# Shared logarithms and exponentials for the norms of query and key units in an attention and feed-forward kernel

## What was changed

21 of the units (query pairs 5 to 7 of block 1, all of blocks 2 and 3, keys of blocks 2 and 3) form seven batches of 2, 2, 2, 3, 4, 4 and 4. The ones matrix of ss is shifted for each unit (`blkz`), so that the sums of unit j land in partitions 32j to 32j+31 of one PSUM bank, accumulated over the batch. One Ln and one Exp then serve the batch, and a product with a selection matrix (`sel`, stage bc) spreads each unit's row over 128 partitions in PSUM, where mul reads it. The raw units wait in `qb` (8 buffers) instead of `qf` (2). The buffers lie where W1q and W2q will be, so the pieces of W1 are quantized in another order. The schedule of the units changes with it; the diff is cut to its core.

```diff
+BATCHES = [[("q", 1, 5), ("q", 1, 6)], [("q", 1, 7), ("k", 2)], [("q", 2, 0), ("q", 2, 1)],
+           [("q", 2, 2), ("q", 2, 3), ("q", 2, 4)], [("q", 2, 5), ("q", 2, 6), ("q", 2, 7), ("k", 3)],
+           [("q", 3, p) for p in range(4)], [("q", 3, p) for p in range(4, 8)]]
+INB = {key: (n, j) for n, keys in enumerate(BATCHES) for j, key in enumerate(keys)}
...
+def put_batch(n, l0):
+
+    keys = BATCHES[n]
+    m = len(keys)
+    for j, key in enumerate(keys):
+        for k, (c0, c1) in enumerate(((0, 2), (2, 3), (3, 5), (5, 6), (6, 8))):
+            put(1, l0 + 6 * j + k, *key, c0, c1)
+        put(1, l0 + 6 * j + 5, "qf", key)
+    L = l0 + 6 * (m - 1) + 5
+    for j, key in enumerate(keys):
+        put(1, L + 1 - (m - 1 - j), "sq", key)
+        put(1, L + 4 - (m - 1 - j), "ss", key)
+        put(1, L + 7 + j, "bc", key)
+        put(1, L + 8 + j, "mul", key)
+    put(1, L + 5, "lnb", n)
+    put(1, L + 6, "exb", n)
...
-put_chunk(1, 38, ("k", 2))
-put_values(1, 44, 2)
-for _p in range(NP):
-    put_chunk(1, 47 + 6 * _p, ("q", 2, _p))
+put_values(1, 56, 2)
+for _n, _l in enumerate((20, 32, 44, 59, 77, 101, 125)):
+    put_batch(_n, _l)
...
-put_chunk(2, 31, ("k", 3))
-for _p in range(NP):
-    put_chunk(2, 37 + 6 * _p + (1 if _p >= 6 else 0), ("q", 3, _p))
...
+    r2a = r2.enter_context(nc.sbuf_tensor("r2a", [128, 4, 2048], FP8))
+    sq2 = r2.enter_context(nc.sbuf_tensor("sq2", [128, 2, 512], F32R))
+    rsl = r2.enter_context(nc.sbuf_tensor("rsl", [128, 512], F32))
+    rsr = r2.enter_context(nc.sbuf_tensor("rsr", [128, 512], F32R))
+    qb = r2.enter_context(nc.sbuf_tensor("qb", [128, 8, 512], F32))
+    r2b = r2.enter_context(nc.sbuf_tensor("r2b", [128, 30, 1024], FP8))
+    sel = r2.enter_context(nc.sbuf_tensor("sel", [128, 4, 128], F32R))
...
+                if key in INB:
+                    n, j = INB[key]
+                    if j == 0:
+                        work_wait(pe, ("ssb", n))
+                        pe.wait_ge(s_mkz, 3)
+                    pe.wait_ge(s_sqp, SQP[key] + 1)
+                    pe.matmul(bank(s), blkz[:, 96 - 32 * j:224 - 32 * j], sq2[:, BIDX[key] % 2, :], start=(j == 0),
+                              stop=(j == len(BATCHES[n]) - 1)).then_inc(s_ss, 1)
+                    return
...
+            elif kind == "bc":
+                n, j = INB[s[1]]
+                work_wait(pe, s)
+                pe.wait_ge(s_bex, n + 1)
+                pe.matmul(bank(s), sel[:, j, :], rsr[:], start=True, stop=True).then_inc(s_bc, 1)
...
+            if t == 8:
+                ve.wait_ge(s_qmul, NB * NP)
+                ve.wait_ge(s_khs, NB)
...
-                dst = W1q[:, t % 8, (t // 8) * 1024:(t // 8 + 1) * 1024]
+                dst = W1q[:, t // 4, (t % 4) * 1024:(t % 4 + 1) * 1024]
...
+                if key in INB:
+                    m = BIDX[key]
+                    if m == 0:
+                        ve.wait_ge(s_wgp, len(WGP))
+                    if m >= 8:
+                        wait_mul(ve, BUNITS[m - 8])
+                    ve.tensor_copy(qb[:, m % 8, :], bank(key)).then_inc(s_qf, 1)
...
+            elif kind == "mkz":
+                ve.wait_ge(s_blkr, 1)
+                ve.wait_ge(s_id, 16)
+                ve.tensor_scalar(blkz[:, 0:224], cfr[:, 0:224], 0.0, None, ALU.mult).then_inc(s_mkz, 1)
+                ve.tensor_copy(sel[:].rearrange("p j (e m) -> p (j e) m", e=2),
+                               ident[:].rearrange("p (g s) -> p g s", s=16)[:, :, 0:1]
+                               .broadcast_to([128, 8, 64])).then_inc(s_mkz, 1)
+                ve.wait_ge(s_mkz, 1)
+                ve.tensor_copy(blkz[:, 96:128].rearrange("p (e s) -> p e s", e=2),
+                               blk.rearrange("p (e s) -> p e s", e=2)[:, :, 0:16]).then_inc(s_mkz, 1)
...
+                if key in INB:
+                    m = BIDX[key]
+                    ve.wait_ge(s_bc, m + 1)
+                    if key[0] == "k":
+                        ve.wait_ge(s_s8, 1)
+                        ve.scalar_tensor_tensor(khsT[:, key[1] * BW:(key[1] + 1) * BW], qb[:, m % 8, :],
+                                                s8col[:, 0:1], bank(("bc", key)), ALU.mult,
+                                                ALU.mult).then_inc(s_khs, 1)
+                    else:
+                        b, p = key[1], key[2]
+                        ve.tensor_tensor(QO[:, p, b * BW:(b + 1) * BW], qb[:, m % 8, :], bank(("bc", key)),
+                                         ALU.mult).then_inc(s_qmul, 1)
+                    return
+                ve.wait_ge(s_urs, LIDX[key] + 1)
...
+            elif kind == "lnb":
+                n = s[1]
+                ac.wait_ge(s_ss, UIDX[BATCHES[n][-1]] + 1)
+                if n > 0:
+                    ac.wait_ge(s_bex, n)
+                ac.activation(rsl[:], pw[:, WBANK["ssb", n], :], AF.Ln, bias=tiny[:, 0:1]).then_inc(s_bln, 1)
+            elif kind == "exb":
+                n = s[1]
+                ac.wait_ge(s_bln, n + 1)
+                if n > 0:
+                    ac.wait_ge(s_bc, BIDX[BATCHES[n - 1][-1]] + 1)
+                ac.activation(rsr[:], rsl[:], AF.Exp, scale=-0.5).then_inc(s_bex, 1)
...
+                if s[1] in INB:
+                    m = BIDX[s[1]]
+                    if m >= 2:
+                        gp.wait_ge(s_ss, UIDX[BUNITS[m - 2]] + 1)
+                    else:
+                        gp.wait_ge(s_wgp, len(WGP))
+                    gp.tensor_tensor(sq2[:, m % 2, :], qb[:, m % 8, :], qb[:, m % 8, :], ALU.mult).then_inc(s_sqp, 1)
...
-            src = W1r[t // 8][t % 8] if t < 32 else W2r[t - 32 if u < 64 else w2row(t - 32)]
+            src = W1r[t % 4][t // 4] if t < 32 else W2r[t - 32 if u < 64 else w2row(t - 32)]
```

More of the change, by code:

```diff
@@ L152 @@
 put_ln(1, 4, 2, 3)
-for _p in range(2, NP):
+put(0, 14, "mkz")
+for _p in range(2, 5):
     put_chunk(1, 6 * _p - 10, ("q", 1, _p))
-put_chunk(1, 38, ("k", 2))
-put_values(1, 44, 2)
-for _p in range(NP):
-    put_chunk(1, 47 + 6 * _p, ("q", 2, _p))
+put_values(1, 56, 2)
+for _n, _l in enumerate((20, 32, 44, 59, 77, 101, 125)):
+    put_batch(_n, _l)
 put_ln(2, 0, 3, 2)
-put_chunk(2, 31, ("k", 3))
-for _p in range(NP):
-    put_chunk(2, 37 + 6 * _p + (1 if _p >= 6 else 0), ("q", 3, _p))
 for _k in range(4):
@@ L225, in w2job @@
     return 2 * (fc % 16) + fc // 16
-UNITS = [s[1] for s in ORDER if s[0] == "ss"]
+UNITS = [("k", 0)] + [s[:-2] for s in ORDER if s[0] in ("k", "q") and s[-1] == 8]
 UIDX = {key: n for n, key in enumerate(UNITS)}
 NU = len(UNITS)
-for _k in ("sq", "ln", "ex", "mul"):
-    assert [s[1] for s in ORDER if s[0] == _k] == UNITS
-assert [("k", 0)] + [s[:-2] for s in ORDER if s[0] in ("k", "q") and s[-1] == 8] == UNITS
+for _k in ("sq", "ss", "mul"):
+    assert [s[1] for s in ORDER if s[0] == _k] == UNITS, _k
+LONE = [key for key in UNITS if key not in INB]
+LIDX = {key: n for n, key in enumerate(LONE)}
+BUNITS = [key for key in UNITS if key in INB]
+BIDX = {key: n for n, key in enumerate(BUNITS)}
+assert BUNITS == [key for keys in BATCHES for key in keys]
+for _k in ("ln", "ex"):
+    assert [s[1] for s in ORDER if s[0] == _k] == LONE
+for _k in ("lnb", "exb"):
+    assert [s[1] for s in ORDER if s[0] == _k] == list(range(len(BATCHES)))
+assert [s[1] for s in ORDER if s[0] == "bc"] == BUNITS
 COPIES = [s[1] for s in ORDER if s[0] == "qf"]
@@ L245 @@
 for _s in ORDER:
-    if _s[0] in ("g2", "cm", "ss"):
+    if _s[0] == "ss" and _s[1] in INB:
+        _key = ("ssb", INB[_s[1]][0])
+    elif _s[0] in ("g2", "cm", "ss", "bc"):
         _key = _s
@@ L255 @@
         continue
-    if _key[0] == "ss" and _key[1] not in EARLY:
+    if _key[0] == "ss" and _key[1] not in EARLY and _key[1] not in INB:
         WBANK[_key] = WBANK[_key[1]]
@@ L263 @@
     _last[_i] = _key
-    if _key[0] in ("k", "q"):
+    if _key[0] == "ssb":
+        _free[_i] = SLOT["lnb", _key[1]]
+    elif _key[0] == "bc":
+        _free[_i] = SLOT["mul", _key[1]]
+    elif _key in INB:
+        _free[_i] = SLOT["qf", _key]
+    elif _key[0] in ("k", "q"):
         _free[_i] = SLOT["mul" if _key in DIRECT else "qf" if _key in EARLY else "ln", _key]
@@ L355, in build_program @@
     rec = sb("rec", [128, 2, 4], F32)
+    blkz = sb("blkz", [128, 224], F32R)
     pabs = sb("pabs", [128, 64], F32)
@@ L386, in build_program @@
     wkv32 = r2.enter_context(nc.sbuf_tensor("wkv32", [128, 2, ND, 64], F32))
+    r2.close()
+    r2 = contextlib.ExitStack()
+    r2a = r2.enter_context(nc.sbuf_tensor("r2a", [128, 4, 2048], FP8))
[5 more added lines that the diff above has]
+    sel = r2.enter_context(nc.sbuf_tensor("sel", [128, 4, 128], F32R))
     r2.close()
@@ L455, in build_program @@
     s_uln = sem("s_uln")
+    s_mkz = sem("s_mkz")
+    s_bln = sem("s_bln")
+    s_bex = sem("s_bex")
+    s_bc = sem("s_bc")
     s_urs = sem("s_urs")
@@ L499, in bank @@
     def bank(key):
+        if key[0] == "ss" and key[1] in INB:
+            key = ("ssb", INB[key[1]][0])
         if key in WBANK:
```

(36 more changed lines are left out.)

## The computation

```python
xn = layernorm(x)                      # x: 8 x 2048 x 1024
k, v = xn @ Wkv                        # one key/value head of 64
q = layer_norm(xn, gamma) @ Wq         # 16 heads of 64
q = l2norm(q) * q_scale ; k = l2norm([null_k, k]) * k_scale
attn = softmax(mask(q @ k.T * 8)) ; o = attn @ [null_v, v]     # causal, first 64 rows free
y = x + o @ Wout + relu(xn @ sign3(W1).T + b1) @ sign3(W2).T + b2   # sign3: round(W/mean|W|) in -1..1
```

## Baseline

| what | value |
|---|---|
| median of three runs | 883.32 us (881.15 to 910.17) |
| profiled execution, its own time | 882.15 us |
| span in the profile, slowest core | 880.4 us (cores 872.0 to 880.4) |
| PE busy, whole span | 792.1 us (90%) |
| ScalarE busy | 454.7 us (52%) |
| VectorE busy | 478.6 us (54%) |
| GpSimd busy | 294.2 us (33%) |
| chain that ended last | PE 65%, DVE 11%, issue 8%, ACT 7%, DMA 6% |

### Its profile

One profiled execution on the slowest core, in us unless ns is written; L12 is line 12 of the kernel. 1 busy time (PEld: TensorE's weight loads), 2 busy tenths in 40 slices (PEclk: granted clock), 3 DMA queues, 4 the chain that ended last, 5 costly groups with the idle time before them and its releaser, 6 DMA issues.

```text
span 880.4 us, 17702 instructions; the slowest of 8 cores (872.0 to 880.4 us)
## 1 busy us (share of the span) xinstructions
PE 792.1 (90%) x6096; PEld 394.7 (45%) x6096; DVE 478.6 (54%) x587; ACT 454.7 (52%) x556; POOL 294.2 (33%) x276
## 2 busy tenths in 40 slices
PE   2776879889998899999998399999999999999998
PEld 2443445445454455555443144444444444444443
DVE  5776786787778476576799973200261004400252
ACT  3566978989999999999432110144102440034300
POOL 2654344424345111211898153400242004410051
PEclk9999999999999899999999699999999999999999
DMA  8818989798557966646856655500145002520031
GB/s 253 269 30 169 211 219 260 252 205 235 193 198 159 223 208 170 214 149 187 207 157 186 183 144 144 138 7 0 22 126 140 1 1 48 144 95 1 1 91 54
DMA packets 65445, 125.30 MB, mean 142 GB/s; under 512 B 33616, under 2 KB 34128, under 8 KB 65360
## 3 DMA queue, kind: packets, MB, share of 16 engines
q1 hardware_dynamic: 59952, 108.54, 43.8%
q0 software_dynamic: 4832, 15.27, 8.7%
q10 hardware_dynamic: 576, 0.35, 0.2%
HBM read 102.20 MB, written 16.78 MB: 135 GB/s over the span
## 4 chain that ended last, share of the span: by engine, by line
PE 65%; DVE 11%; issue 8%; ACT 7%; DMA 6%; SPq 2%; POOL 1%; DVEq 0%; ACTq 0%; POOLq 0%
PE ps L750 20%; PE pw L737 11%; PE pav L737 8%; PE ps L690 6%; ACT attnT L1148 5%; PE pw L664 5%; PE pav L710 5%; PE pw L637 4%; DVE atmp L855 3%; DVE W2q L861 3%; DMA Wqb<-Wout 2%; PE pw L780 2%; PE pav L780 2%; SPq L1324 1%; DMA xr_sb<-x 1%
## 5 line engine op out<-in xcount | busy, mean ns | idle before, releaser
L1148 ACT ACTIVATE attnT<-ps,negC 128x1024 bf16<-128x1024 f32 (+1 forms) x320 | 305.9, 1013 | 30.0 <-PE ps L690 28.8
L1177 ACT ACTIVATE h_sb<-ps,b1s,hsc 128x512 f16<-128x512 f32 x128 | 99.2, 777 | 308.3 <-PE ps L750 289.1
L750 PE MATMUL ps<-xnT,W1q 128*128 128x512 bf16 x1024 | 225.9, 382 | 14.1 <-ACT h_sb L1177 14.1
L750 PEld LDWEIGHTS ps<-xnT,W1q 128*128 128x128 fp8e4 x1024 | 100.7, 99 | 137.0 <-issue 18.1
L1227 POOL TENSOR_TENSOR attnT<-attnT,od_mask 128x256 bf16<-128x256 bf16 x128 | 93.0, 736 | 198.9 <-ACT attnT L1148 196.7
L690 PE MATMUL ps<-QO,khsT 64*128 64x512 bf16 (+3 forms) x640 | 116.9, 360 | 22.7 <-ACT attnT L1148 14.9
L710 PEld LDWEIGHTS pav<-vones,attnT 128*128 128x128 bf16 x2176 | 101.5, 99 | 71.0 <-issue 28.6
L710 PE MATMUL pav<-vones,attnT 128*128 128x65 bf16 x2176 | 117.2, 196 | 7.6 <-DVE o_sb L986 5.3
L1014 DVE TENSOR_TENSOR S<-h_sb 128x1024 f16<-128x1024 f16 x14 | 15.9, 1134 | 162.0 <-ACT h_sb L1177 161.7
L637 PE MATMUL pw<-xnT,Wqb 128*128 128x512 bf16 x248 | 78.0, 395 | 7.5 <-ACT rs L1135 3.1
L1258 POOL TENSOR_TENSOR stg<-stg,utmp 128x512 f32<-128x512 f32 x7 | 8.8, 1264 | 221.5 <-DVE utmp L1057 221.5
(11 more groups left out here) (134 smaller groups left out, 776.8 us busy)
## 6 DMA issues: line engine op xcount, KB each, us to landing
stg<-W1T SPq DMA_DIRECT2D x64, 512.0 KB, 5.7
stg<-W2T SPq DMA_DIRECT2D x64, 512.0 KB, 4.9
ypart<-xw SPq DMA_DIRECT2D x32, 256.0 KB, 5.0
stg<-ypart SPq DMA_DIRECT2D x16, 512.0 KB, 4.0
stg<-x POOLq DMA_DIRECT2D x16, 512.0 KB, 7.4
y<-stg SPq DMA_DIRECT2D x15, 512.0 KB, 2.9
xr_sb<-x SPq DMA_DIRECT2D x8, 512.0 KB, 11.2
wq<-Wq SPq DMA_DIRECT2D x8, 512.0 KB, 13.2
```

Source lines behind the costliest of these rows:

```text
L750: mm = pe.matmul(ps[:, k % 4, :], W1q[:, c, fc * 128:(fc + 1) * 128], xnT[:, c, g * BW:(g + 1) * BW], start=(c == 0), stop=(c == ND - 1))
L1148: ac.activation(attnT[:, st % 6, :, j0:512], ps[:, 2 * (st % 2):2 * (st % 2) + 2, 0:512 - j0], AF.Exp, bias=negC[:, 0:1]).then_inc(s_exp, 1)
L1177: ac.activation(h_sb[:, fc, :], ps[:, (g * NF + n) % 4, :], AF.Relu, bias=b1s[:, fc:fc + 1], scale=hsc[:, 0:1]).then_inc(s_h, 1)
```

## On the chip

New time over old: 1.0092, so slower.

The changed kernel takes 890.16 us (median of six runs, 886.44 to 894.43) against 882.62 us for the kernel before in the same sessions. The ratio is 1.0092 with a 95% interval from 1.0058 to 1.0126: slower by 0.9%. The profiled execution took 891.26 us; its cores span 877.6 to 889.7 us, before 872.0 to 880.4 us. The first excerpt is the page's slices of the kernel after (core 4), to be held against those of before.

A forecast was written before the change was run, and what follows sets the result against it. Attention was taken as bound by ScalarE, with the limit moving to PE: 17.5 us of PE idle less 6.5 us of products leaves 11 us, a third gained, so 883.3 less 3.7 gives 879.6 us, range 872 to 888.

The forecast's parts named there:

- The limit in the stretch: Attention steps 52 to 191, about 130 to 285 us: ScalarE tighter (141.9 of 150 us busy), PE close behind (132.5).
- The 16 us of relief: ScalarE in attention: logarithms and exponentials go from 42 to 14; 28 fewer at 0.57 us each are 16 us.
- The 6.5 us of new products: PE in attention: 21 added spreading products at 0.31 us each, 6.5 us in all.
- idle time treated as one pool: PE, 150 to 300 us: 17.5 us idle less 6.5 leaves 11 us; a third comes back, 3.7 us.
- The clock: PE in attention: a lower clock named among what keeps part of the 11 us idle from being gained; no own size.
- The strongest other side: PE waits at each batch's first spreading product, ScalarE not the limit: about 897, more likely near 888 us; no own chance.
- Behind attention: After attention, the chain through W2's quantization on VectorE moves forward with the attention steps, so the 3.7 us reaches the end.

## Review

### Why the prediction was wrong

The prediction was 879.6 us, a gain of 3.7 us; the kernel took 890.16 us, 0.9% more than before.

**The main cause of the measured 0.9%** is where the change put the tail of a batch, the sums, spreading products and multiplications in neighbouring slots. With the same instructions in other slots (in the batches of three and four the sums later and the spreading products every second slot, in one batch of two the second spreading product two slots later), the kernel took 881.01 us, ratio 1.0013 instead of 1.0092. TensorE's standing before these products fell from 8.7 to 1.8 us in the mean of the cores, and its time at half clock in steps 64 to 192 from 11.9 to 5.3 us.

**The limit in the stretch.** The prediction took ScalarE as the tighter engine and TensorE as close behind. The order was right: with the logarithms and exponentials of the 21 units cut to 64 columns and nothing else changed, the kernel took 875.2 us, ratio 0.9938. TensorE was less close than its busy share said: in that run it did 137.7 us of work in the 150 us in which it had done 132.5 us. The stretch was placed at about 130 to 285 us; step 52 begins at 118.6 us in the mean of the cores and step 192 at 283.0 us.

**The 16 us of relief.** 28 instructions of 0.57 us are gone as predicted; ScalarE's busy time in the span fell from 454.7 to 442.6 us. That is 12.1 us and not 16. Time in which two records overlap is counted once, and an exponential that stands alone overlaps with none, which takes a part of the difference (307.0 us for the 320 of them, before 305.9 us).

**The 6.5 us of new products.** The prediction subtracted 21 times 0.31 us from TensorE's idle time. That was TensorE's time and not the kernel's. The same number of products added to the kernel before, with no wait of their own, cost nothing that can be told apart (ratio 1.0009, interval 0.9991 to 1.0027). Cut from 512 to 64 columns in the kernel after, the spreading products gave back 2.5 us, within the noise of the two.

**The step that failed: idle time treated as one pool.** The prediction took TensorE's idle time of 17.5 us, subtracted the products and let a third of the rest come back, 3.7 us. That supposes that each product finds its inputs ready. The new places do not grant that. A unit's sum used to stand four slots behind the copy it depends on; a batch puts two to four squares, sums, spreading products and multiplications into neighbouring slots, each of which needs the one before it, and a PSUM bank or buffer that an operation of VectorE or GpSimd frees. Whenever that engine is late (3.85 us for a weight tile, the output of a pair, a square of 2.02 us), TensorE, which works in order, stands with all scores behind it, and the scores are only two steps ahead of ScalarE. TensorE stood 9.3 us before sums and spreading products on core 5, where it had stood 0.1 us.

**The clock, which had no term of its own.** The prediction named a lower clock among what is not for the taking, but as a share of idle time that is there anyway. The new stands brought more of it. TensorE was granted 1.2 instead of 2.4 GHz for 11.9 us of steps 64 to 192, before for 5.9 us (mean of the cores). On one core that stood 1.70 us before a spreading product and kept the full clock, ten steps took 12.5 us; on the seven cores where the clock fell behind the same stand they took 14.0 us. Before the change it was 12.1 us, and with the tails in other slots and neither stand nor fall 11.0 us in the median, so stand and fall cost about 1.5 us each. In the kernel with the tails in other slots, nine steps near the end of the stretch took 11.5 and 11.6 us on the two cores at full clock, 12.9 to 13.1 us on the five with 3.4 us at half clock and 13.9 us on the one with 6.8 us. By these rows 1 us at half clock costs 0.35 to 0.45 us, so the 6.0 us more come to an estimate of 2 to 3 us of the 9.9 us that steps 64 to 192 lost (the start of the last exponential moved by 7.6 us only, as in steps 52 to 64 it was the kernel before that stood and ran at half clock). TensorE's idle time in these steps is 17.9 us, before 17.8 us: the stands took the place of other idle time, and what grew is its busy time, by the new products and by products at half clock. That a stand brings the fall is suggested by the traces and not shown: the two kernels that have this stand of 1.7 us show the fall behind it on 15 of their 16 cores, the six without it on none of 48, but other falls remain where these stands are gone.

**The strongest other side** said that TensorE waits at the first spreading product of a batch for the shared exponential, 1 us a batch, and that ScalarE was not the limit, so that the products are paid on top; it came to a likely 888 us. The time was 890.16 us, just above it, but that nearness is luck. The place was another: the exponential released 0.5 us of the standing of core 5, VectorE and GpSimd nearly all the rest. ScalarE was the limit, as the 875.2 us with the relief alone show, and the products were not paid in full. The range ended at 888 us and should have reached further.

**Behind attention**, where the prediction let any gain arrive at the end in full, that path was right: the part from the last exponential on took 459.4 against 458.8 us, and what attention lost arrived at the end.

**What stays open.** With the tails spaced the kernel is still 6.6 us behind the relief alone (1.0013 against 0.9938). The work of the products does not show in it: with the tails spaced and the spreading products cut to 64 columns as well, the kernel took 883.26 us, ratio 1.0030. It is hardly the remaining 1.8 us of standing, nor the clock over the whole stretch (5.3 us at half clock in steps 64 to 192 against 4.5 us). What the timeline offers is unevenness. With the tails spaced, on core 5, a sum and two projection products share a slot:

```profile
158.98 0.39 PE L769 MATMUL ps<-QO,khsT 64*128 64x512 bf16 x2
...
159.30 0.50 PE L714 MATMUL pw<-sq,blkz 128*128 128x512 f32 x1
...
159.64 0.60 PE L702 MATMUL pw<-xnT,Wqb 128*128 128x512 bf16 x2
159.81 1.11 ACT L1273 ACTIVATE attnT<-ps,negC 128x1024 bf16<-128x1024 f32 x1 [0.25 <-issue]
...
160.18 0.39 PE L769 MATMUL ps<-QO,khsT 64*128 64x512 bf16 x2
...
160.50 0.39 PE L702 MATMUL pw<-xnT,Wqb 128*128 128x512 bf16 x1
```

Between the scores at 158.98 and those at 160.18 TensorE works without a gap for 1.20 us, where ScalarE takes 1.00 us for a step. Such slots cost time that lighter slots cannot give back, since only two steps of scores are held. That is argued from the timeline and was not tried. Nor is it settled which stands weigh most: with only two places mended (the second spreading product of one batch of two later, and the sums of the batch of three later with what follows them) the kernel took 887.78 us, ratio 1.0086 (1.0055 to 1.0117), and 6.9 of the 8.7 us of standing were left, as another product of the batch of three waited instead.

**The late square.** The square that took 2.02 us on GpSimd ran beside a quantizing instruction of VectorE with two SBUF inputs; none of the other 20 squares of these batches on that core did, and they took 1.03 to 1.05 us. The Trainium skill, "GPSIMD Engine Reference", section "Key points", says that GpSimd "Shares its SBUF interfaces with VectorE", with contention when VectorE runs in a two-port mode or has two SBUF inputs. The trace agrees as far as this one square goes.

### What to carry to other kernels

Where engines follow a static order, what an operation costs is decided less by its duration than by the distance to what it depends on. A batch turns slack of several slots into a chain of neighbours, so space the links of its tail by the worst lateness of the engines that serve them before judging the sharing. Read the granted clock next to each wait: the steps behind several of the waits here ran at half clock, and at one of them that cost as much as the wait. Then try the relief by itself: cutting the columns of the instructions to be saved showed in one run that 5.5 us could be had, and doubling a product showed what the added work costs where it stands freely.

### What the hardware showed unexpectedly

A product of 128x64 took 0.268 us from start to end and one of 128x512 0.478 us, so with an eighth of the columns the record lasts more than half as long. At half clock a sum of 128x512 lasted 0.79 instead of 0.50 us and a pair of score products 0.61 instead of 0.39 us, less than double. And a step of exponentials is steady: 1.00 us for 128x1024 in every kernel here when nothing interferes, though one record lasts 1.12 us, so neighbouring records overlap by 0.12 us, and the plain count of busy time understates how regular ScalarE is.
